# Out-of-range row numbers for the unused lanes of an indirect gather, with a bound on the gather

### What does this kernel compute?

```python
def _L0(x, edge_index):                       # plain sum
    out = segment_sum(x[src], dst)
# _L1, twice: relation sums (8 edge types)
    m = relu(h[src] + xe)
    sums = segment_sum(m, etype * n + dst)    # then mean, einsum with weight, root, batch norm
# _L2: normalised sum
    agg = segment_sum(xw[src] * norm, dst) + b
# _L3, twice: attention
    alpha = einsum(q[dst], k[src]) / sqrt(ch); alpha = segment_softmax(alpha, dst)
    out = segment_sum(v[src] * alpha, dst) + x @ ws + bs
```

### What was edited?

The lists of row numbers are therefore made after the local numbers, with some more VectorE instructions, and the slots are set to zero once at the start.

```diff
+OUTSIDE = 8192.0
@@ the gathers
                         nc.gpsimd.indirect_dma_start(
                             out=ring[:, s, :], out_offset=None, in_=table,
-                            in_offset=bass.IndirectOffsetOnAxis(ap=idx[:, par, k:k + 1], axis=0)).then_inc(gath[s], 16)
+                            in_offset=bass.IndirectOffsetOnAxis(ap=idx[:, par, k:k + 1], axis=0),
+                            bounds_check=NP - 1, oob_is_err=False).then_inc(gath[s], 16)
@@ at the start
             v.memset(arena[:, 0:NB * A0], 0.0).then_inc(dve_done, own.up())
+            v.memset(rings[:, 0:4096], 0.0).then_inc(dve_done, own.up())
@@ list A
-                    v.tensor_copy(srcA[:, 0:SA].rearrange("p (g u) -> p g u", u=2), by_couple(bank[3])).then_inc(dve_done, own.up())
...
                     v.tensor_tensor(locA[:, 0:SA].rearrange("p (g u) -> p g u", u=2), by_couple(bank[2]),
                                     a.rearrange("p (g u) -> p g u", u=1).broadcast_to([P, cols, 2]), ALU.add).then_inc(dve_done, own.up())
+                    dve.wait_ge(dve_done, own.count())
+                    below, above = tmp_s[:, 0, 0:SA], tmp_s[:, 1, 0:SA]
+                    v.tensor_scalar(below, locA[:, 0:SA], 0.0, OUTSIDE, ALU.is_lt, ALU.mult).then_inc(dve_done, own.up())
+                    v.tensor_scalar(above, locA[:, 0:SA], float(width), OUTSIDE, ALU.is_ge, ALU.mult).then_inc(dve_done, own.up())
+                    dve.wait_ge(dve_done, own.count())
+                    v.tensor_tensor(below, below, above, ALU.add).then_inc(dve_done, own.up())
+                    dve.wait_ge(dve_done, own.count())
+                    v.tensor_tensor(srcA[:, 0:SA].rearrange("p (g u) -> p g u", u=2), by_couple(bank[3]),
+                                    below.rearrange("p (g u) -> p g u", u=2), ALU.add).then_inc(dve_done, own.up())
@@ list B, in each of its two halves
-                    v.tensor_copy(srcB[:, w], bank[4][:, 0:hw]).then_inc(dve_done, own.up())
...
                     v.tensor_copy(tileB[:, w], bank[5][:, 0:hw]).then_inc(dve_done, own.up())
+                    dve.wait_ge(dve_done, own.count())
+                    v.tensor_copy(srcB[:, w], locB[:, w]).then_inc(dve_done, own.up())
+                    dve.wait_ge(dve_done, own.count())
+                    v.tensor_scalar(srcB[:, w], srcB[:, w], KEYSTEP - 1, None, ALU.bitwise_and).then_inc(dve_done, own.up())
+                    dve.wait_ge(dve_done, own.count())
+                    v.tensor_copy(a, srcB[:, w]).then_inc(dve_done, own.up())
+                    dve.wait_ge(dve_done, own.count())
+                    v.tensor_scalar(a, a, float(width), OUTSIDE, ALU.is_ge, ALU.mult).then_inc(dve_done, own.up())
+                    dve.wait_ge(dve_done, own.count())
+                    v.tensor_tensor(srcB[:, w], bank[4][:, 0:hw], a, ALU.add).then_inc(dve_done, own.up())
```

### What does the profiler show before the change?

The page is one execution under the profiler, slowest core; times in us unless marked ns, Lnnn a source line. Parts: engine busy times, 40 slices in busy tenths (PEclk is TensorE's granted clock), DMA queues, the critical chain, the costliest instruction groups (busy, mean ns, idle before and its releaser), DMA issues.

```text
span 4502.6 us, 73107 instructions
## 1 busy us (share of the span) xinstructions
PE 3067.1 (68%) x12255; PEld 2075.0 (46%) x12256; DVE 2921.8 (65%) x8899; ACT 982.5 (22%) x3628; POOL 2834.8 (63%) x2906
## 2 busy tenths in 40 slices
PE   5888866777785577777636666537667765766675
PEld 5777753333335233333524444316555553555553
DVE  5222237777778677777862222268888886888787
ACT  0000002222223222222310000014444442222222
POOL 3777776777771577777017777716666652666664
PEclk7555556666659666666855555568988887888888
DMA  2221114333340333333112112113333322333332
GB/s 68 52 52 52 52 40 112 104 105 104 105 92 0 100 105 104 104 104 104 6 28 52 52 52 53 49 52 88 90 89 91 90 76 72 89 88 89 87 89 75
DMA packets 288760, 339.79 MB, mean 75 GB/s; under 512 B 63778, under 2 KB 226780, under 8 KB 288732
## 3 DMA queue, kind: packets, MB, share of 16 engines
q0 software_dynamic: 107520, 250.80, 20.6%
q1 hardware_dynamic: 181212, 88.70, 6.9%
HBM read 324.53 MB, written 14.71 MB: 75 GB/s over the span
## 4 chain that ended last, share of the span: by engine, by line
POOL 32%; issue 22%; PE 15%; DVE 13%; DMA 11%; ACT 4%; DVEq 2%; POOLq 1%; ACTq 0%; SPq 0%
POOL rings L403 32%; DMA rings<-h_table,idx 7%; PE bank L636 5%; DMA rings<-kv_table,idx 3%; PE bank L735 3%; ACT arena L530 2%; DVE Y L994 1%; PE bank L677 1%; PE bank L651 1%; DVE arena L1153 1%; PE bank L579 1%; DVE arena L903 1%; PE bank L705 1%; DVE rings L1116 1%; PE bank L698 1%
## 5 line engine op out<-in xcount | busy, mean ns | idle before, releaser
L403 POOL DMA_INDIRECT rings<-h_table,idx x1968 | 1865.3, 948 | 903.6 <-issue 802.4
L403 POOL DMA_INDIRECT rings<-kv_table,idx x928 | 930.6, 1003 | 614.6 <-issue 348.2
L636 PE MATMUL bank<-rings 128*128 128x256 f32 x2080 | 1022.6, 613 | 361.5 <-ACT rings L456 202.4
L903 DVE TENSOR_TENSOR arena<-bank,arena 128x256 f32 (+2 forms) x1504 | 577.2, 384 | 986.5 <-PE bank L579 437.3
L579 PE MATMUL bank<-rings 128*128 128x128 f32 x1856 | 722.8, 494 | 319.7 <-DMA rings<-h_table,idx 267.0
L636 PEld LDWEIGHTS bank<-rings 128*128 128x128 f32 x2080 | 469.2, 274 | 913.9 <-DVE arena L903 702.6
L579 PEld LDWEIGHTS bank<-rings 128*128 128x128 f32 x1856 | 468.0, 313 | 517.4 <-DMA rings<-h_table,idx 376.3
L456 ACT ACTIVATE rings<-rings 128x128 f32<-128x128 f32 x1040 | 321.1, 309 | 823.4 <-DVE rings L976 816.1
L976 DVE TENSOR_TENSOR rings<-rings 128x128 f32<-128x128 f32 x1040 | 306.4, 295 | 216.7 <-DMA rings<-h_table,idx 206.3
L705 PE MATMUL bank<-arena,rings 128*128 x1888 | 308.0, 313 | 151.6 <-ACT rings L517 151.6
L735 PE MATMUL bank<-arena,rings 128*128 128x137 f32 (+1 forms) x1856 | 318.6, 339 | 115.5 <-DVE arena L1153 63.4
(11 more groups left out here) (186 smaller groups left out, 2919.0 us busy)
## 6 DMA issues: line engine op xcount, KB each, us to landing
rings<-in_edge_attr SPq DMA_DIRECT2D x1040, 64.0 KB, 1.9
rings<-h_table,idx POOLq DMA_INDIRECT x1968
rings<-kv_table,idx POOLq DMA_INDIRECT x928
kv_table<-arena SPq DMA_DIRECT2D x2, 3200.0 KB, 11.1
h_table<-H SPq DMA_DIRECT2D x3, 1600.0 KB, 7.3
h_table<-arena SPq DMA_DIRECT2D x1, 1600.0 KB, 7.1
out<-X SPq DMA_DIRECT2D x1, 1536.0 KB, 6.9
wrel<-in_L_gnn_weight SPq DMA_DIRECT2D x2, 512.0 KB, 5.5
```

The costliest lines, as they stand in the source:

```text
L403: nc.gpsimd.indirect_dma_start(out=ring[:, s, :], out_offset=None, in_=table, in_offset=bass.IndirectOffsetOnAxis(ap=idx[:, par, k:k + 1], ...
L636: nc.tensor.matmul(bank[k][:, 0:SEG], ring_xe[:, s, :], ring_oh2[:, s, :], start=True, stop=True)\
L903: v.tensor_tensor(a, bank[(per * par + k) % 8][:, 0:width], a, ALU.add).then_inc(ev(ph + ".added"), 1)
```

### What were the times without the change?

| | before |
|---|---|
| time, median of 3 | 4512.31 us (4507.69 to 4514.95) |
| span of the profiled execution | 4502.6 us |
| TensorE matmul busy | 3067.1 us (68%) |
| VectorE busy | 2921.8 us (65%) |
| GpSimd busy | 2834.8 us (63%) |
| ScalarE busy | 982.5 us (22%) |
| gathers issued | 1968 of 128 x 512 B, 928 of 128 x 1 KB |
| moved by the queue of the gathers | 250.80 MB, 20.6% of 16 engines' span |

### Did it help?

The kernel now needs 3.4% more time.

| | before | after |
|---|---|---|
| time, median of 4 | 4510.0 us (4481.04 to 4514.95) | 4658.19 us (4652.09 to 4666.41) |
| span of the profiled execution | 4502.6 us | 4650.3 us |
| moved by the queue of the gathers | 250.80 MB | 217.99 MB |
| GpSimd busy | 2834.8 us | 3016.5 us |

The kernel became slower, by a ratio of 1.0335 (95% interval 1.0302 to 1.0369), or 148 us.

What follows compares the result with a forecast made beforehand. The prediction took GpSimd's back-to-back gathers to bound the kernel where the change acts. Its terms, +49 us, +12 us, +5 us and -14 us, sum to about +50 us: 4560 us, range 4370 to 4800.

Steps and rivals of the forecast that it cites:

- That GpSimd sets the pace in the first four phases: In sum, rel0, rel1 and gcn, gathers follow without a pause, 1.25 us from start to start; 1968 gathers are 2460 us.
- That one more register instruction per gather is hidden: On GpSimd's sequencer, one more register load for the bound should be hidden in the 0.30 us between gathers.
- The check adds 0.02 to 0.03 us to each gather: In each gather, comparing 128 row numbers with the bound adds 2 to 3% of 0.94 us; +49 us over 1968 gathers.
- Little is given back for skipped rows: In the gathers, skipping about 10.6% (list A) and 20.2% (list B) of rows saves GpSimd little, as bytes aren't the limit.
- the prediction's strongest way to the other side: Gather time follows rows described: nearly 290 us less in four phases, 4220 us, or some 4370 if half is fixed.
- Half the cost in the attention: The 928 attention gathers, partly hidden, cost about half as much each for the bound check: +12 us.
- 14 us for shorter waits: In the attention, shorter transfers cut a tenth of VectorE's 136.6 us wait for gathers: -14 us.
- About 5 us at the start: At the start, the memset of 4096 columns (about 3.5 us) and some list arithmetic add +5 us.

### Why was the prediction wrong: the cost of the bound was guessed at half its size?

The main cause of the 148 us is the bound itself. An indirect DMA of 128 rows takes GpSimd 997 ns with a bound and 944 ns without one (medians), whatever its row numbers. With the bound alone, on the old row numbers, where nothing is skipped, the kernel took 4674.68 us against 4517.42 us for the kernel before on the same chip, a ratio of 1.0356 (1.0333 to 1.0378); the whole change has 1.0335 (1.0302 to 1.0369).

Below, the first four phases are the sum, the two relation layers and the normalised sum (gcn), with 1968 gathers together; the two attention phases have the other 928.

- **That GpSimd sets the pace in the first four phases: right.** The distance from gather to gather went from 1.25 to 1.30 us, and the four phases grew by 134.6 us of the 147.7 us between the two spans.
- **That one more register instruction per gather is hidden: right.** 2896 of them were added, 29 ns each, and the pause between gathers is 0.30 us as before.
- **The check adds 0.02 to 0.03 us to each gather, by a guess: this is the step that failed.** The direction held, the size didn't: the runs show 0.053 us. 1968 gathers at 0.053 us are 104 us, where the sum had 49 us. The term stood on no row of the trace before, so the forecast of a slower kernel rested on a guess too, and that its direction held is in part luck.
- **What the sum didn't have: gathers that VectorE makes longer.** 134.6 us less 104 us leaves 30 us in the four phases. 19 us of it are longer gathers in gcn, and some 8 us in the relation layers. In gcn the making of the one-hot matrices (a comparison of two inputs in SBUF, 0.43 us) started 0.05 to 0.28 us ahead of 131 gathers and ran into them, and 123 of the 464 gathers took over 1.04 us, up to 1.25 us. With that instruction cut from 0.43 to 0.17 us the longest gather took 1013 ns and gcn 603.5 instead of 623.4 us. The Trainium skill, in SBUF — State Buffer, section Who interferes with whom, says that a VectorE instruction with two inputs in SBUF contends with a GpSimd instruction that reads SBUF; its section Summary: rules for kernel authors adds that the second one to issue fully blocks until the first is done. The trace agrees for a gather that comes second: it is longer by 0.30 us less the lead of the one-hots, so that its end moves one for one with theirs. It differs for one-hots that come second: those that started 0.06 us or more into a gather took 0.43 us as ever and didn't wait for its end. Only those that started within the 0.045 us ahead of a gather were the longer ones themselves, 0.46 to 0.50 us. In the relation layers most of the long gathers meet VectorE's addition of the gathered rows and the edge rows, again two inputs in SBUF; no run isolates that.
- **Why they meet more often isn't shown.** The slower pace alone doesn't decide it. With the bound alone 152 of gcn's gathers were over 1.04 us; with every row skipped, at the same pace, none was; with the list work alone, at the old pace, 61 were. A tenth of a us in when the one-hots are made decides whether a gather gets longer.
- **Little is given back for skipped rows: right, and on GpSimd it is nothing at all.** With every row skipped the median gather took 1000 ns, and the sum and the relation layers were within 0.5 us of their lengths with the whole change. So the prediction's strongest way to the other side, that a gather's time goes with the rows it describes (4370 us or less), is false. A skipped row isn't dropped either: with all rows skipped the queue still moved the same 107520 packets, with 4 B for each row in place of 512 or 1024 B. That fits a GpSimd that still writes something for each row; what it writes isn't shown.
- **Half the cost in the attention, less 14 us for shorter waits: the half was right, the 14 us weren't.** The two attention phases grew by 22.7 us, where the terms gave -2 us. Half of 928 gathers at 0.053 us is 25 us: their gathers took 50 us longer and the pauses between them became 27 us shorter. VectorE's wait for gathered data went up from 136.6 to 151.7 us. With the bound alone, all bytes moved, it was 168.2 us and the two phases took 1377.6 us together, against 1381.8 us with the whole change: fewer bytes went with a shorter wait, but not with shorter phases. Only with all rows skipped did one of the two gain much, 35.7 us.
- **About 5 us at the start: right.** The first gather starts 5.2 us later, and the list work alone measured 1.0022 (1.0006 to 1.0038), 5.4 us.
- **14.7 us came back in the stretches between the phases and at the end, which the sum didn't have.** This is what skipping rows gives back. In single profiled executions these stretches are together 598.7 us with the whole change, 598.1 us with all rows skipped and 598.5 us with the short one-hots; they are 613.4 us before, 612.2 us with the bound alone and 618.5 us with the list work alone. After the first relation layer's last gather VectorE has 9 of its additions to do in the three kernels that skip rows, and 11 in the three that don't. A likely reason is that the last 7 steps of that list are padding, whose rows are all skipped, so that their data land sooner; no run isolates that.

The granted clock fell too, from 0.693 to 0.658 of full speed on average, but it isn't what made the first four phases longer. In sum and gcn it is 0.50 to 0.52 before and after, near the lower level of 1.2 GHz, and these two grew by 71 us together; and in the relation layers, where it fell from 0.64 and 0.66 to 0.56 and 0.60, the time between the gathers stayed at 158 us each. What it cost in the attention no run isolates; with the bound alone it was 0.673 in a longer run.

### What carries over to other kernels?

Where GpSimd issues gather after gather without a pause, the time is the number of gathers times the time GpSimd takes for one; bytes saved inside a gather bought next to nothing here (14.7 of 4510 us, and that between the phases), and an option on the instruction is paid on every one of them. Ask of such an option first what it adds to the instruction with nothing else changed: that run needed one line and gave the whole result. And a change of pace or of bytes can move where two engines' instructions meet, so look at the spread of the durations by phase and not only at the median.

### What did the runs show of the hardware?

- A gather of 128 rows takes GpSimd 53 ns more with a bound (944 to 997 ns), in every class of skipped rows from none to all 128. With rows of 1 KB it is 52 ns (946 to 998 ns).
- A skipped row isn't dropped from the transfer: it stays as 4 B in the same number of packets. By the trace a gather with all rows skipped lands 2.1 us after its issue; with a tenth of the rows skipped, as in the changed list of gcn, the median was 2.5 us there (in the run with the narrow one-hots).
- VectorE's comparison of two inputs in SBUF (0.43 us) that starts 0.05 to 0.28 us ahead of a gather makes the gather longer by 0.30 us less the lead, to within 0.02 us, in 366 of 366 meetings in five traces. That is as if the gather had to wait, 0.13 us after its start, for the end of the comparison (an estimate: 0.43 less 0.30 us).
- When the comparison starts less than 0.045 us ahead, it is the one that waits (0.46 to 0.50 us, 105 meetings), and from 0.06 us after the start of a gather on neither is longer. Cut to 0.17 us, it lengthens no gather even when it starts 0.1 us ahead.
